# Value rounds of the wide attention blocks placed one unit later, at the even units

## Chip, cores and metric

The kernel runs on one core of a Trainium2 chip. The time is device microseconds (us) of one execution, median of several runs. The engines that matter here are PE (TensorE, matrix products), ACT (ScalarE), DVE (VectorE), POOL (GpSimd) and SP (SyncE, which issues the DMAs).

## What is computed

Four graph layers over 2708 nodes with 128 features, each followed by a residual and a layer norm. The third layer, attention with 128 heads of 8 features over all pairs of nodes, takes nearly all the time, and only it is touched:

```python
q = (x @ Wq.T).reshape(d, n, h)      # d = 128 heads, n = 2708 nodes, h = 8
k = (x @ Wk.T).reshape(d, n, h)
v = (x @ Wv.T).reshape(d, n, h)
a = jnp.einsum('dnh,dmh->dnm', q, k) * scale
a = a + spatial_encoding + edge_encoding      # both are adj here
a = jax.nn.softmax(a, axis=2)
out = jnp.einsum('dnm,dmh->dnh', a, v)
out = out.reshape(n, h * d)
return out @ Wo.T
```

## The kernel before, in words

The attention goes over query blocks: four wide ones of 512 queries (`MAIN`) and two narrow ones of 330 (`REST`). In each block it goes over the 128 heads, two per pass of the loop (`two_heads`, first head j = 0, second j = 1). So there are 512 wide and 256 narrow heads, one after the other. For one head two things run side by side.

**The head's own softmax and sums.** The 2708 keys are 22 tiles of 128, two tiles to a unit, so a head has units 0 to 10 (`UNITS` = 11). PE computes the logits of a unit into one of two pairs of PSUM banks (`psS`, lines 862 to 890); units alternate between the pairs. In an even unit the adjacency is first put into the pair by ACT (`seed`, line 1130), and PE adds two matmuls (L864) to it. In an odd unit PE computes the second tile plainly (first L864), turns the adjacency of the first tile in with four transposes (L888) and adds its logits (second L864), while DVE adds the adjacency to the second tile (`add`, L1472). ACT then takes the exponentials of both tiles (L1152) into `probs`; after exponential u the pair is free, and the seed of unit u + 2 can be written. A value round (`values`, L898) multiplies the exponentials of two units by the values into the one bank `psO`: rounds 0 to 4 take units (0, 1), (2, 3) and so on to (8, 9), round 5 takes unit 10 and is half as long. When all six are done, ACT copies `psO` out (`keep_sums`, L1140), and POOL folds the four row groups of the copy (L1262, L1264). Round 0 of the next head overwrites `psO`, so it must come behind that copy.

**The scores for the maxima of the head two further on.** PE computes 24 score chunks (18 in a narrow head; `score`, L859), three PSUM banks in rotation (`psP`), and DVE reduces each to a maximum (`largest`, L1451). Chunk c + 3 may be written when DVE is through with chunk c. At the end of a head DVE joins the maxima (L1460), POOL splits them, DVE turns them (L1465) and SP moves them to where the logits use them.

**Order.** Every engine works through its instructions in the order in which they are written. In PE's list (lines 926 to 944) each unit is followed by one or two of its score chunks, then by the rounds that `old_rounds` (of the head before) and `rounds_at` (of this head) put at this unit, then by the unit's remaining chunks. `spread` gives unit 0 and unit 5 three chunks and all others two. In DVE's list (lines 1490 to 1511) the addition of odd unit u stands ahead of the maximum of chunk 2, 6, 10, 15 and 19 for u = 1, 3, 5, 7 and 9. In ACT's list (lines 1142 to 1167) each unit has its exponential, after even units the seed of u + 2, after unit 9 the seed of unit 0 of the next head; the copy of the sums of the head before stands behind the seed of unit 2 in wide heads.

Of the kernel before, what the change touches and what calls it, by code (L numbers as in the profile page):

```python
# [46 lines left out]
UNITS = MT // 2  # L47
ROUNDS = (MT + 3) // 4
# [16 lines left out]
def program(nc, x, adj, w0, b0, w1, att_src, att_dst, wq, wk, wv, wo, w3, b3, ident_in, out):  # L65
    ctx = ExitStack()
    with ctx:
# [3 lines left out]
        def sem(name):  # L71
            return ctx.enter_context(nc.semaphore(name))
# [170 lines left out]
        logits, pv_rounds = sem("logits"), sem("pv_rounds")  # L243
        exp_done = [sem(f"exp_done{j}") for j in range(2)]
# [21 lines left out]
        MAIN = Kind(4, 128, 4, 0, 0)  # L266
# [21 lines left out]
        def first_of_block(s):  # L288

            return isinstance(s.k, int) and s.k == 0 and s.j == 0  # L290
# [57 lines left out]
        def pair(j, u):  # L348

            return 2 * ((u + j) % 2)  # L350
# [13 lines left out]
        def chunks_of(s):  # L364

            return [(s, c) for c in range(s.kind.chunks)] if s else []

        def old_rounds(before, u):

            if before.kind is MAIN:  # L370
                return (ROUNDS - 1,) if u == 0 else ()
            return (ROUNDS - 2, ROUNDS - 1) if u == 1 else ()

        def rounds_at(s, u):

            if s.kind is MAIN:
                return {3: (0,), 5: (1,), 7: (2,), 9: (3,), 10: (4,)}.get(u, ())
            return {5: (0, 1), 9: (2, 3)}.get(u, ())

        def spread(n, u):  # L380

            return min(n, -(-u * n // UNITS))
# [307 lines left out]
        def _(pe):  # L690
# [157 lines left out]
            def score(s, c, freed):  # L848
                t, cc = divmod(c, NC)
                r, w = s.kind.rt, chunk(cc)  # L850
                if c == 0:
                    pe.wait_ge(kq_max_in[s.j], 64)
                    pe.sem_inc(kq_max_in[s.j], -64)
                if c == 2:
                    pe.wait_ge(part_done, s.number)
                else:
                    freed[0] += 1
                    pe.wait_ge(taken, freed[0])
                pe.matmul(psP[0:r, c % 3, 0:w], q_max[s.j][0:KQ, t * P:t * P + r], k_max[s.j][0:KQ, cc * CW:cc * CW + w],  # L859
                          start=True, stop=True).then_inc(scored, 1)  # L860
# [8 lines left out]
            def unit(s, u, turn):  # L869
                if is_seeded(u):  # L870
                    pe.wait_ge(seeded, 6 * turn + u // 2 + 1)
                    first = logit(s, u, 0, False)
                    if u == 0:
                        first.then_inc(kq_free, 1)
                    logit(s, u, 1, False).then_inc(logits, 1)
                    return
                if u == 1:
                    pe.wait_ge(exp_done[1 - s.j], UNITS)
                else:
                    pe.wait_ge(exp_done[s.j], u - 1)  # L880
                if u == 5:
                    pe.sem_inc(exp_done[1 - s.j], -UNITS)
                logit(s, u, 1, True).then_inc(plain, 1)
                r = s.kind.rt
                if first_of_block(s):
                    wait_tables(pe, s, u)
                for t in range(s.kind.nt):
                    pe.matmul(psS[:, pair(s.j, u), t * r:(t + 1) * r], adj_natural[0:r, t, u // 2, :], ident[0:r, 0:r],  # L888
                              start=(t == 0), stop=False, is_transpose=True, skip_group_check=True)
                logit(s, u, 0, False).then_inc(logits, 1)  # L890

            def values(s, rnd, tables_leave=False):
                last, w = rnd == ROUNDS - 1, s.kind.w
                half = (w // 2 + 1) // 2 * 2
                for g in range(4):
                    c = 4 * rnd + (g // 2 if last else g)
                    n0, n1 = ((0, half) if g % 2 == 0 else (half, w)) if last else (0, w)
                    mm = pe.matmul(psO[32 * g:32 * g + 32, n0:n1], vpad[s.j][:, c, :], probs[:, c // 2, c % 2, n0:n1],  # L898
                                   start=(rnd == 0), stop=last, skip_group_check=True)
                    if g == 0 and tables_leave:  # L900
                        mm.then_inc(tables_left, 1)
                mm.then_inc(pv_rounds, 1)
# [15 lines left out]
            def two_heads(before, now, then, after):  # L918
                freed = [0]
                for turn, (s, n2) in enumerate(zip(now, then)):  # L920
                    jobs = chunks_of(n2)
                    pe.wait_ge(kq_exp_in[s.j], 64)
                    pe.sem_inc(kq_exp_in[s.j], -64)
                    pe.wait_ge(max_in[s.j], 16)
                    pe.sem_inc(max_in[s.j], -16)
                    for u in range(UNITS):
                        unit(s, u, turn)
                        here = jobs[spread(len(jobs), u):spread(len(jobs), u + 1)]
                        early = 2 if u == 0 and s.kind is MAIN else 1
                        for n, c in here[0:early]:  # L930
                            score(n, c, freed)
                        if before:
                            for rnd in old_rounds(before, u):
                                if u == 0:
                                    pe.wait_ge(exp_done[before.j], UNITS)
                                values(before, rnd, first_of_block(s) and rnd < ROUNDS - 1)
                        if rounds_at(s, u) and 0 in rounds_at(s, u):
                            pe.wait_ge(v_padded, turn + 1)
                        for rnd in rounds_at(s, u):
                            if u == UNITS - 1:  # L940
                                pe.wait_ge(exp_done[s.j], UNITS - 1)
                            values(s, rnd, turn == 1 and after)
                        for n, c in here[early:]:
                            score(n, c, freed)
                    before = s
                if freed[0]:
                    pe.sem_inc(taken, -freed[0])
                pe.sem_inc(seeded, -12)
                pe.sem_inc(v_padded, -2)
# [65 lines left out]
        def _(act):  # L1015
# [121 lines left out]
            def keep_sums(s):  # L1137
                act.wait_ge(o_out[s.j], 16)
                act.sem_inc(o_out[s.j], -16)  # L1139
                act.activation(obuf[s.j][:, 0:s.kind.w], psO[:, 0:s.kind.w], ACT.Copy).then_inc(o_kept, 1)  # L1140

            def two_heads(before, now, then, after):
                for turn, (s, n1) in enumerate(((now[0], now[1]), (now[1], then[0]))):
                    w = s.kind.w
                    for u in range(UNITS):
                        slot = pair(s.j, u)
                        if u == 0:
                            act.wait_ge(pv_rounds, ROUNDS * turn + ROUNDS - 2)
                        act.wait_ge(logits, UNITS * turn + u + 1)
                        if not is_seeded(u):  # L1150
                            act.wait_ge(added, 5 * turn + u // 2 + 1)
                        act.activation(probs[:, u, :, 0:w], psS[:, slot:slot + 2, 0:w], ACT.Exp, scale=2.0)\  # L1152
                            .then_inc(exp_done[s.j], 1)
                        if u in (0, 2, 4, 6, 8):
                            act.wait_ge(exp_done[s.j], u + 1)
                            if first_of_block(s):
                                wait_tables(act, s, u + 2)
                            seed(s, u + 2)
                        if u == (0 if s.kind is MAIN else 2) and before:
                            act.wait_ge(pv_rounds, ROUNDS * turn + ROUNDS)  # L1160
                            keep_sums(before)
                        if u == UNITS - 2 and n1:
                            act.wait_ge(exp_done[s.j], u + 1)
                            if turn == 1 and after:
                                wait_tables(act, n1, 0)
                            seed(n1, 0)
                    before = s
                act.sem_inc(logits, -2 * UNITS)
                act.sem_inc(added, -10)
                act.sem_inc(pv_rounds, -2 * ROUNDS)  # L1170
                if after:
                    act.drain().then_inc(tables_free, 1)
# [408 lines left out]
```

## Time and profile before

| | us |
|---|---|
| median of 3 runs | 14094.0 (14093.82 to 14103.32) |
| profiled execution, device time | 14102.0 |
| its span in the profile | 14100.1 |
| first to last `keep_sums` in wide blocks (511 recorded from 785.7 on) | 785.7 to 10325.9 |
| the same in narrow blocks | 10345.6 to 13838.2 |

In the profile a row names engine, source line, operation, output and input. The idle time in square brackets is that of the engine just before the instruction, with what ended it. Matmuls are pipelined: the distance between starts is what a matmul takes of PE, its recorded duration is longer.

### The profile page before, as it was taken

The numbers are of one execution on the slowest core, as the hardware profiler recorded it, in microseconds if no ns is written. First come the engines' busy times: TensorE is split into PE (matmuls) and PEld (weight loads), VectorE is DVE, ScalarE is ACT, GpSimd is POOL, SyncE is SP. The second block draws the span as 40 slices with busy tenths as digits, with TensorE's granted clock in tenths as the row PEclk, the third lists the DMA queues.
The fourth block names the chain that finished last, engine by engine and source line by source line (L and its number), as shares of the span: only waits on it lengthen the run. The fifth ranks groups of instructions, "written<-read, shape, count | busy, mean of one in ns | idle before, by whom it ended". The sixth has DMA issues, their size and how long they took to land. (4 is left out here: it accounts for less than half of the span.)

```text
span 14100.1 us, 289877 instructions
## 1 busy us (share of the span) xinstructions
PE 13411.9 (95%) x87490; PEld 5732.1 (41%) x87490; DVE 12462.4 (88%) x39683; ACT 12318.1 (87%) x14308; POOL 4830.1 (34%) x9238
## 2 busy tenths in 40 slices
PE   6889999999999999999999999999999999999998
PEld 4333333333333333333333333333344444444445
DVE  3789999999999998999999999999989999899995
ACT  2679999999999999999999999999988888888883
POOL 0023333333333333333333333333333333333331
PEclk8899999999999999999999999999999999999999
DMA  7533333332222223222222322222232222322224
GB/s 259 192 94 60 60 61 61 61 92 57 56 55 55 56 56 86 56 56 56 56 56 56 87 55 56 56 56 56 56 86 73 72 72 73 88 73 73 73 72 142
DMA packets 1192204, 1064.74 MB, mean 76 GB/s; under 512 B 721704, under 2 KB 1017656, under 8 KB 1185256
## 3 DMA queue, kind: packets, MB, share of 16 engines
q1 hardware_dynamic: 1192080, 1063.19, 29.3%
q8 instruction: 66, 1.08, 0.0%
q14 instruction: 58, 0.48, 0.0%
HBM read 967.10 MB, written 107.16 MB: 76 GB/s over the span
## 5 line engine op out<-in xcount | busy, mean ns | idle before, releaser
L1451 DVE CUSTOM_DVE_ANT_0 arena<-psP,arena 128x452 f32<-128x452 f32 (+3 forms) x16896 | 9979.4, 622 | 1155.3 <-PE psP L859 1008.2
L1152 ACT ACTIVATE arena<-psS 128x1024 f32<-128x1024 f32 (+1 forms) x8448 | 7593.8, 916 | 992.1 <-PE psS L864 651.7
L859 PE MATMUL psP<-arena 72*128 72x452 bf16 (+1 forms) x16893 | 5521.1, 362 | 265.6 <-DVE part_max L1451 240.1
L864 PE MATMUL psS<-arena 75*128 75x512 bf16 (+1 forms) x16896 | 5272.2, 356 | 176.4 <-ACT psS L1130 120.2
L1130 ACT ACTIVATE psS<-arena 128x1024 f32<-128x1024 f32 (+1 forms) x4608 | 4272.0, 927 | 203.2 <-DMA arena<-in_adj 53.6
L898 PE MATMUL psO<-arena 128*32 128x512 f32 (+4 forms) x36864 | 4008.3, 522 | 1.4 <-ACT arena L1152 1.2
L859 PEld LDWEIGHTS psP<-arena 72*128 72x128 bf16 (+1 forms) x16893 | 1737.9, 105 | 4408.0 <-DVE part_max L1451 3414.3
L1264 POOL TENSOR_TENSOR arena<-arena 9x512 f32<-9x512 f32 (+1 forms) x2304 | 2621.3, 1138 | 184.7
L1472 DVE TENSOR_TENSOR psS<-psS,arena 128x512 f32<-128x512 f32 (+1 forms) x3840 | 2425.1, 632 | 30.7 <-PE psS L864 29.8
L888 PE MATMUL psS<-ident,arena 128*128 128x128 f32 (+1 forms) x14080 | 2117.0, 268 | 0.0
L864 PEld LDWEIGHTS psS<-arena 75*128 75x128 bf16 x16896 | 1596.2, 99 | 1262.1 <-ACT psS L1130 393.4
L888 PEld LDWEIGHTS psS<-ident,arena 128*128 128x128 f32 (+1 forms) x14080 | 1775.7, 141 | 461.9 <-issue 3.7
L1262 POOL COPY arena<-arena 9x512 f32<-9x512 f32 (+1 forms) x2304 | 1267.9, 550 | 1798.8 <-POOLq L1257 786.8
L898 PEld LDWEIGHTS psO<-arena 128*32 128x32 f32 x36864 | 805.3, 108 | 1680.3 <-issue 1057.6
L1451 DVE DVE_READ_ACCUMULATOR2_ANT part_max<- 128x1 f32 (+1 forms) x16896 | 1402.3, 83 | 0.0
L1239 POOL COPY arena<-arena 128x168 f32<-128x168 f32 x768 | 247.9, 323 | 3005.2 <-DMA arena<-v_tiles 3005.2
L1245 POOL CAST cut_parts<-neg_max 128x4 bf16<-128x4 f32 x768 | 142.3, 185 | 3183.7 <-DVE neg_max L1460 3183.7
L1140 ACT ACTIVATE arena<-psO 128x512 f32<-128x512 f32 (+1 forms) x768 | 405.9, 529 | 1.3 <-ACTq L1139 1.3
L1217 POOL MEMSET arena<- 128x108 bf16 (+6 forms) x12 | 8.4, 697 | 700.1 <-DVE arena L1415 518.8
L742 PE MATMUL psS<-arena 128*128 128x512 f32 (+2 forms) x528 | 212.3, 557 | 17.2 <-DMA arena<-adj_t 11.3
L1247 POOL TENSOR_TENSOR cut_rest<-neg_max,cut_parts 128x4 f32<-128x4 f32 x768 | 153.0, 199 | 62.1
L1251 POOL TENSOR_TENSOR cut_parts<-cut_rest,cut_parts 128x4 bf16<-128x4 f32 x768 | 152.7, 199 | 61.3
(125 smaller groups left out, 2362.5 us busy)
## 6 DMA issues: line engine op xcount, KB each, us to landing
arena<-k_parts SPq DMA_DIRECT2D x1536, 380.8 KB
arena<-in_adj SPq DMA_DIRECT2D x57, 1354.0 KB, 9.5
arena<-q_parts SPq DMA_DIRECT2D x3072, 24.0 KB
arena<-v_tiles SPq DMA_DIRECT2D x768, 88.0 KB, 2.9
arena<-adj_t SPq DMA_DIRECT2D x27, 1536.0 KB
arena<-q_parts SPq DMA_DIRECT2D x1536, 15.5 KB
adj_t<-arena SPq DMA_DIRECT2D x15, 1536.0 KB
q_parts<-arena SPq DMA_DIRECT2D x33, 512.0 KB, 6.1
```

What stands on the lines that cost most here:

```text
L859: pe.matmul(psP[0:r, c % 3, 0:w], q_max[s.j][0:KQ, t * P:t * P + r], k_max[s.j][0:KQ, cc * CW:cc * CW + w], start=True, stop=True).then_in ...
L864: return pe.matmul(psS[:, pair(s.j, u) + x, 0:kind.w].rearrange("p (t n) -> p t n", t=kind.nt), k_exp[s.j][0:KQ + 3, c * P:(c + 1) * P], q ...
L888: pe.matmul(psS[:, pair(s.j, u), t * r:(t + 1) * r], adj_natural[0:r, t, u // 2, :], ident[0:r, 0:r], start=(t == 0), stop=False, is_trans ...
L898: mm = pe.matmul(psO[32 * g:32 * g + 32, n0:n1], vpad[s.j][:, c, :], probs[:, c // 2, c % 2, n0:n1], start=(rnd == 0), stop=last, skip_gro ...
L1130: act.activation(psS[:, slot:slot + 2, 0:w], adj_turned[:, seed_at(u):seed_at(u) + 2, 0:w], ACT.Copy)\
L1140: act.activation(obuf[s.j][:, 0:s.kind.w], psO[:, 0:s.kind.w], ACT.Copy).then_inc(o_kept, 1)
L1152: act.activation(probs[:, u, :, 0:w], psS[:, slot:slot + 2, 0:w], ACT.Exp, scale=2.0)\
L1239: pool.tensor_copy(vpad[s.j][:, 0:T - 1, 0:HD], vraw[s.j][:, 0:T - 1, :])
L1262: pool.tensor_copy(moved_sums, o[32 * g:32 * g + HD + 1, 0:w]).then_inc(fold_step, 1)
L1264: ins = pool.tensor_tensor(sums, sums, moved_sums, ALU.add)
L1451: dve.tensor_tensor_reduce(junk[0:r, c % 3, 0:w], psP[0:r, c % 3, 0:w], adj_rows[0:r, t, cc * CW:cc * CW + w], 1.0, LOWEST, ALU.add, ALU.m ...
L1472: dve.tensor_tensor(psS[:, bank, 0:w], psS[:, bank, 0:w], adj_turned[:, add_at(u), 0:w], ALU.add)\
```

## The change

The rounds of a wide head stand one unit later. Rounds 0 to 3 go from units 3, 5, 7 and 9 to units 4, 6, 8 and 10; round 4 goes from unit 10 to unit 0 of the next head, round 5 from there to unit 1. Since round 5 now ends later, ACT's copy of the sums goes from behind the seed of unit 2 to between the exponential of unit 2 and the seed of unit 4. In narrow heads the rounds stay where they were, and the copy goes from behind the seed of unit 4 to ahead of it. The waits follow: round 4 waits for ten exponentials of the old head at unit 0, the own wait of the former round 4 at unit 10 goes, and ACT's first exponential asks for one round less.

```diff
@@ -368,13 +368,13 @@
         def old_rounds(before, u):
 
             if before.kind is MAIN:
-                return (ROUNDS - 1,) if u == 0 else ()
+                return {0: (ROUNDS - 2,), 1: (ROUNDS - 1,)}.get(u, ())
             return (ROUNDS - 2, ROUNDS - 1) if u == 1 else ()
 
         def rounds_at(s, u):
 
             if s.kind is MAIN:
-                return {3: (0,), 5: (1,), 7: (2,), 9: (3,), 10: (4,)}.get(u, ())
+                return {4: (0,), 6: (1,), 8: (2,), 10: (3,)}.get(u, ())
             return {5: (0, 1), 9: (2, 3)}.get(u, ())
@@ -932,13 +932,11 @@
                         if before:
                             for rnd in old_rounds(before, u):
                                 if u == 0:
-                                    pe.wait_ge(exp_done[before.j], UNITS)
+                                    pe.wait_ge(exp_done[before.j], UNITS - 1)
                                 values(before, rnd, first_of_block(s) and rnd < ROUNDS - 1)
                         if rounds_at(s, u) and 0 in rounds_at(s, u):
                             pe.wait_ge(v_padded, turn + 1)
                         for rnd in rounds_at(s, u):
-                            if u == UNITS - 1:
-                                pe.wait_ge(exp_done[s.j], UNITS - 1)
                             values(s, rnd, turn == 1 and after)
@@ -1145,20 +1143,20 @@
                         if u == 0:
-                            act.wait_ge(pv_rounds, ROUNDS * turn + ROUNDS - 2)
+                            act.wait_ge(pv_rounds, ROUNDS * turn + ROUNDS - 3)
                         act.wait_ge(logits, UNITS * turn + u + 1)
                         if not is_seeded(u):
                             act.wait_ge(added, 5 * turn + u // 2 + 1)
                         act.activation(probs[:, u, :, 0:w], psS[:, slot:slot + 2, 0:w], ACT.Exp, scale=2.0)\
                             .then_inc(exp_done[s.j], 1)
+                        if u == 2 and before:
+                            act.wait_ge(pv_rounds, ROUNDS * turn + ROUNDS)
+                            keep_sums(before)
                         if u in (0, 2, 4, 6, 8):
                             act.wait_ge(exp_done[s.j], u + 1)
                             if first_of_block(s):
                                 wait_tables(act, s, u + 2)
                             seed(s, u + 2)
-                        if u == (0 if s.kind is MAIN else 2) and before:
-                            act.wait_ge(pv_rounds, ROUNDS * turn + ROUNDS)
-                            keep_sums(before)
```

## Rows read from the trace of the kernel before

**Rows 1.** Windows of the wide blocks: span, busy us (instructions) by engine, clock, DMA.

```profile
785.00:10340.00 9555.00, 9315.78 (x58225) 3628.82 (x58227) 8758.10 (x28077) 8874.81 (x9196) 3482.05 (x6129) 1.00 0.26 61
```

**Rows 2.** Groups by line, wide blocks: busy, mean ns, idle before, releaser.

```profile
L859 PE MATMUL psP<-arena 72*128 72x452 bf16 x12249 | 3969.3, 358 | 232.0 <-DVE part_max L1451 230.7
```

**Rows 3.** Line 1140 in the wide blocks: count, ns, first and last start.

```profile
L1140 ACT ACTIVATE arena<-psO x511: 577/578/582, 785.7 to 10325.9; 128x512 f32<-128x512 f32 x171
```

**Rows 4.** Timeline of PE, two wide heads: start, length, engine, line, [idle].

```profile
3006.47 0.38 PE L864 MATMUL psS<-arena 75*128 75x512 bf16 x1
...
3008.84 0.36 PE L859 MATMUL psP<-arena 72*128 72x448 bf16 x1 [0.35 <-DVE part_max L1451]
...
3009.68 0.38 PE L864 MATMUL psS<-arena 75*128 75x512 bf16 x1
...
3010.56 0.35 PE L859 MATMUL psP<-arena 72*128 72x452 bf16 x1
3010.84 1.06 PE L898 MATMUL psO<-arena 128*32 128x512 f32 x8
3011.84 0.36 PE L859 MATMUL psP<-arena 72*128 72x452 bf16 x1
3012.04 0.60 PE L864 MATMUL psS<-arena 75*128 75x512 bf16 x2
3012.47 0.55 PE L859 MATMUL psP<-arena 72*128 72x452 bf16 x2
3012.86 0.38 PE L864 MATMUL psS<-arena 75*128 75x512 bf16 x1
...
3016.31 0.38 PE L864 MATMUL psS<-arena 75*128 75x512 bf16 x1
...
3025.45 0.38 PE L864 MATMUL psS<-arena 75*128 75x512 bf16 x1
...
3028.03 0.39 PE L864 MATMUL psS<-arena 75*128 75x512 bf16 x1
```

**Rows 5.** Timeline of DVE, start of the first of these heads.

```profile
3006.45 0.63 DVE L1451 CUSTOM_DVE_ANT_0 arena<-psP,arena 128x452 f32<-128x452 f32 x1 [0.62 <-PE psP L859]
...
3007.00 0.62 DVE L1451 CUSTOM_DVE_ANT_0 arena<-psP,arena 128x452 f32<-128x452 f32 x1
...
3007.55 0.69 DVE L1472 TENSOR_TENSOR psS<-psS,arena 128x512 f32<-128x512 f32 x1
3008.15 0.62 DVE L1451 CUSTOM_DVE_ANT_0 arena<-psP,arena 128x452 f32<-128x452 f32 x1
```

**Rows 6.** Timeline of ACT, the same two heads.

```profile
3008.34 1.94 ACT L1152 ACTIVATE arena<-psS 128x1024 f32<-128x1024 f32 x2 [0.26 <-DVE psS L1472]
...
3012.67 1.02 ACT L1152 ACTIVATE arena<-psS 128x1024 f32<-128x1024 f32 x1 [0.39 <-PE psS L864]
3013.73 1.03 ACT L1130 ACTIVATE psS<-arena 128x1024 f32<-128x1024 f32 x1
...
3021.33 1.00 ACT L1152 ACTIVATE arena<-psS 128x1024 f32<-128x1024 f32 x1
3022.36 1.03 ACT L1130 ACTIVATE psS<-arena 128x1024 f32<-128x1024 f32 x1
...
3025.52 1.03 ACT L1130 ACTIVATE psS<-arena 128x1024 f32<-128x1024 f32 x1
3026.48 0.58 ACT L1140 ACTIVATE arena<-psO 128x512 f32<-128x512 f32 x1
3026.96 1.93 ACT L1152 ACTIVATE arena<-psS 128x1024 f32<-128x1024 f32 x2
```

**Rows 7.** Timeline of ACT, units 2 to 4 of a narrow head.

```profile
12024.48 0.72 ACT L1130 ACTIVATE psS<-arena 128x660 f32<-128x660 f32 x1
12025.13 0.43 ACT L1140 ACTIVATE arena<-psO 128x330 f32<-128x330 f32 x1
```

**Rows 8.** Timeline of PE, the same stretch of the narrow head.

```profile
12025.26 0.45 PE L864 MATMUL psS<-arena 75*128 75x330 bf16 x2 [0.43 <-ACT psS L1130]
```

## The prediction

> **What bounds the kernel now.** I read the windows of the wide blocks first. There PE is busy 9316 of 9555 us, ACT 8875, DVE 8758, POOL 3482, at full clock [rows 1]: three engines are nearly full, so what decides is the order in which they wait for each other. Line 1140 runs once per head, 511 times from 785.7 to 10325.9, so a wide head takes 9540.2 / 510 = 18.71 us [rows 3].
>
> Then I read PE's timeline, looking only at distances between starts [rows 4]. From unit 3 at 3009.68: 0.88 to the score of the odd unit, 0.28 to the round, 1.00 to the next score, 0.20 to unit 4, 0.43 to its first score, 0.39 for two scores; unit 5 starts at 3012.86. These six pieces fill the 3.18 us without a gap: nothing waits there, PE is the bound. From unit 5 to 7 (3012.86 to 3016.31) it is 3.45, where 3.18 and one score (0.19) make 3.37: 0.08 lost. The real loss stands at the head's start. Units 1 and 2 hold no round before unit 3, so that 0.88 + 0.39 + 0.43 + 0.39 = 2.09 would do. The two heads shown take 3006.47 to 3009.68 = 3.21 and 3025.45 to 3028.03 = 2.58: 1.12 and 0.49 too much, mean 0.805. The releaser is DVE (score at 3008.84, [0.35]; in the stage 230.7 us [rows 2], less than 0.805 x 512 = 412, since recorded matmul lengths cover part of a gap). DVE comes late into the head because it got few scores around rounds 4 and 5, and in the first head of a pair because of a further gap of 0.62 at 3006.45 [rows 5].
>
> **The change, part by part.** No instruction is added or removed but two waits that other waits imply; rounds, seeds, scores are the same, so PE's pure work is too. Only waits change. I go from unit to unit with the pieces above.
>
> *What goes.* Between a head's last score and unit 3 of the next, PE now has rounds 4 and 5 instead of 5 alone: 1.00 plus 0.28 - 0.19 = 1.09 more, while DVE's list there is unchanged. That covers the 0.49 fully and the 1.12 but for 0.03: -0.80 per head. The 0.08 behind unit 5 goes with round 1 from there.
>
> *Unit 4 waits for its seed.* Units 2 and 3 have no round any more, so PE wants unit 4 only 2.09 after unit 2. ACT needs from unit 2: 0.63 to its exponential (3012.04 [rows 4] to 3012.67 [rows 6]), 0.96 to the copy of the sums, which now comes next (as from 3025.52 to 3026.48), 0.48 to the seed (as 3026.48 to 3026.96), 1.03 for the seed [rows 6], and 0.06 for the release: in a narrow head a seed that starts at 12024.48 and takes 0.72 lets unit 4 go at 12025.26 [rows 7, 8]. Sum 3.16, so PE waits 1.07. The narrow heads, which never had rounds at units 2 to 4, show this very wait, [0.43] [rows 8]. Before, round 0 in unit 3 covered it: 2.09 + 1.09 = 3.18, and no copy was in the chain.
>
> That the copy counts in full rests on ACT not overtaking: in the trace it sits between seed and exponentials, both pushed behind it [rows 6]. The Trainium skill (TensorE: Matmul & The Clock Gate, section on the architectural detail of the array) says the same, that the queues of ScalarE and VectorE are strictly first in, first out; the seed then pays for the copy. If a ready seed could pass it, the wait would be 0.59, and the time some 246 us lower.
>
> *Unit 0 of the next head waits for its seed.* It needs the pair that unit 9 used. From unit 9: the addition can start when the first logit matmul is through, 0.38 [rows 4] and a release of 0.04 (an estimate below the 0.06); 0.79 to the exponential (3007.55 [rows 5] to 3008.34 [rows 6]); 1.03 to the seed (3021.33 to 3022.36 [rows 6]); 1.03 and 0.06 as above: 3.33. PE is there after 0.88 + 0.39 for unit 9, now without a round, and 0.43 + 0.28 + 1.00 + 0.20 for unit 10: 3.18. Wait 0.15. Before, rounds 3 and 4 stood between.
>
> *The third score of unit 5 waits for DVE.* Its bank is freed by the maximum of chunk 10, which in DVE's list stands behind the addition of unit 5. From unit 5: 0.42 to the addition, 0.60 to the maximum (3007.55 to 3008.15 [rows 5]), 0.69 to the freed score (3008.15 to 3008.84 [rows 4, 5]): 1.71. PE is there after 0.88 + 0.19 + 0.19 = 1.26. Wait 0.45. Before, round 1 stood in front of it. Units with two scores need the bank of a maximum ahead of the addition, and don't wait.
>
> *Without cost, and what covers it.* Rounds 4 and 5 wait for exponentials 9 and 10, due before unit 1. The copy comes some 2.3 us later against unit 3 (1.59 behind unit 2, so 0.77 behind unit 3; before 1.55 ahead of it, 3026.48 against 3028.03), so POOL's fold, SP's load of the next values behind it and the store of the sums come later. POOL is busy 36% [rows 1], and those values are wanted only at the next head's unit 4. If that cover failed, up to 2.3 x 512 = 1180 us were at stake. The waits of the block changes shift by a unit, five times in all. In narrow heads the copy goes ahead of seed 4, which unit 4 awaits already: at most its 0.43 x 256 = 110 us, at least nothing. I take nothing, as exponential 3, behind both in ACT's list either way, is not moved and gates unit 5.
>
> *Sum.* Gone 0.80 + 0.08, new 1.07 + 0.15 + 0.45 = 1.67: +0.79 per wide head, times 512 = +404 us. The profiled execution took 14102.0 us (span 14100.1), 8 above the median of the runs; on the median: 14094 + 404, about **14498 us**, 2.9% slower.
>
> **Rivals.**
> 1. *Milder* (12%): the waits for seed 4 come, but the wait of unit 5 is absorbed, as a PE that waits at unit 4 lets DVE run ahead: +0.34, 14268 us. Against it: the addition can't start before unit 5's own matmul, however early DVE is.
> 2. *Faster* (12%): the 0.88 goes, and seed 4 is in time. Mechanism: ACT, freed from the clumping at units 9 to 0, comes to unit 2 without backlog, and its chain fits below PE's path. With 0.15 and 0.45 left: -0.28 x 512 = -143, 13951 us. It decides at a wait of 0.28 at unit 4, that is when the chain takes 2.37 instead of 3.16. Against it: the chain starts with unit 2's own logits, so no lack of backlog shortens it.
> 3. *No change* (7%): not PE but a full partner engine sets 18.71, and the waits only move about: 14094 us. By occupancy ACT has 8875 of 9555 us (93%) and loses no work [rows 1]. The Trainium skill (Perfetto Trace Analysis, Identifying the Most-Contended Engine) speaks for it: busy time is no good measure for matmuls, the engine of highest occupancy is the one to improve. By that rule ACT binds, and the time stays. Against it: six PE pieces that meet end to end, while ACT idles [0.39] at 3012.67 [rows 4, 6].
> 4. *Worse* (9%): the new waits come and half of the old ones stay, because DVE enters the head late after all; or the narrow heads pay: +1.19 x 512 or so, 14700 us.
>
> **How the numbers follow.** The forecast has 60%. Its own uncertainty is the 0.04 estimate, the copy (0.48 in the chain or hidden) and the narrow heads, 14250 to 14610. For 8 in 10 the range takes in the milder case and reaches to the worse one: 14240 to 14700. What lies below are the cases of no change and faster, about 2 in 10. A measurement of this kernel can tell about 0.2% from no change. Chances: faster 0.12, within 0.2% 0.07, slower 0.81.
>
> **What would show it.** In the changed profile line 1140 comes every 19.5 us in wide blocks. PE's timeline has a gap ahead of unit 4 with the seed (L1130) as releaser, nearly 1 us, one of 0.1 to 0.2 ahead of unit 0, one ahead of the third score of unit 5 with DVE as releaser, and none at the scores of unit 2. ACT has copy and seed 4 back to back behind exponential 2. The narrow heads keep their period. I am wrong if unit 4 starts 2.1 to 2.4 after unit 2, if the scores of unit 2 still wait, or if PE shows new gaps at the rounds.

## The result and the profile after

| | us |
|---|---|
| before, median of 4 runs | 14096.88 (14093.82 to 14103.32) |
| changed, median of 4 runs | 14542.44 (14532.94 to 14544.56) |
| ratio | 1.0314, 95% interval 1.0302 to 1.0326 |
| predicted | 14498 (14240 to 14700) |
| span of the profiled execution | 14542.6 |

The change costs 446 us, where 404 were forecast. Line 1140, ACT's copy of the sums, is now line 1138. Its line in the wide blocks (count, duration, first and last start; the last one copies the sums of the last wide head):

```profile
L1138 ACT ACTIVATE arena<-psO x512: 588/591/605, 787.2 to 10779.4; 128x512 f32<-128x512 f32 x171
```

That is 9992.2 / 511 = 19.55 us per wide head, against 18.71 in [rows 3]: +0.84, times 512 = 430 us. In the narrow blocks the copies come every 13.78 us (10796.5 to 14282.6, 253 intervals) against 13.75 before: 8 us in all. So nearly everything lies in the wide heads.

The windows of the wide blocks, columns as in [rows 1]:

```profile
785.00:10780.00 9995.00, 9371.13 (x58259) 3654.06 (x58251) 8660.36 (x28088) 8848.64 (x9202) 3481.76 (x6132) 1.00 0.24 59
```

PE, ACT and DVE are busy as long as before, within 1.2% (9316, 8875 and 8758 us [rows 1]), at the same full clock, in 440 us more. The time went into waits. Which ones, the groups by line of the same stretch tell (busy, mean ns, idle before and its releasers):

```profile
L859 PE MATMUL psP<-arena 72*128 72x452 bf16 x12255 | 3895.5, 358 | 151.8 <-DVE part_max L1449 151.8
L864 PE MATMUL psS<-arena 75*128 75x512 bf16 x11246 | 3785.9, 381 | 471.9 <-ACT psS L1128 454.2 <-PEq L925 6.4 <-ACT arena L1150 0.2
...
L1470 DVE TENSOR_TENSOR psS<-psS,arena 128x512 f32<-128x512 f32 x2556 | 1782.9, 698 | 962.8 <-PE psS L864 960.2
```

The logits and the additions in the kernel before, to compare:

```profile
L864 PE MATMUL psS<-arena 75*128 75x512 bf16 x11240 | 3780.3, 380 | 6.7 <-PEq L925 5.2 <-ACT arena L1152 1.1 <-ACT psS L1130 0.4
...
L1472 DVE TENSOR_TENSOR psS<-psS,arena 128x512 f32<-128x512 f32 x2555 | 1775.8, 695 | 2.5 <-PE psS L864 1.9
```

PE's scores wait less for DVE than in [rows 2] (151.8 against 230.7 us), and its logits now wait 454.2 us for ACT's seed (L1128), where it was 0.4. DVE idles 960 us ahead of its additions instead of 2: it is no longer late, it waits for PE. One whole head in PE's timeline, from unit 0 to unit 0 of the next head:

```profile
3025.90 0.59 PE L864 MATMUL psS<-arena 75*128 75x512 bf16 x2
...
3028.01 0.38 PE L864 MATMUL psS<-arena 75*128 75x512 bf16 x1
...
3029.94 0.60 PE L864 MATMUL psS<-arena 75*128 75x512 bf16 x2
3030.38 0.55 PE L859 MATMUL psP<-arena 72*128 72x448 bf16 x2
3030.76 0.38 PE L864 MATMUL psS<-arena 75*128 75x512 bf16 x1
...
3031.64 0.55 PE L859 MATMUL psP<-arena 72*128 72x452 bf16 x2
3033.07 0.60 PE L864 MATMUL psS<-arena 75*128 75x512 bf16 x2 [0.89 <-ACT psS L1128]
...
3034.99 0.38 PE L864 MATMUL psS<-arena 75*128 75x512 bf16 x1
...
3035.87 0.54 PE L859 MATMUL psP<-arena 72*128 72x448 bf16 x2
3036.70 0.36 PE L859 MATMUL psP<-arena 72*128 72x452 bf16 x1 [0.29 <-DVE part_max L1449]
3036.90 0.60 PE L864 MATMUL psS<-arena 75*128 75x512 bf16 x2
...
3042.03 0.38 PE L864 MATMUL psS<-arena 75*128 75x512 bf16 x1
...
3043.29 0.59 PE L864 MATMUL psS<-arena 75*128 75x512 bf16 x2
...
3045.38 0.61 PE L864 MATMUL psS<-arena 75*128 75x512 bf16 x2
```

The three waits stand where they were forecast. Unit 4 (3033.07) comes 1.43 after two scores that take 0.39: 1.04 lost. The third score of unit 5 (3036.70) comes 0.83 after the first two instead of 0.39: 0.44 lost. Unit 10 to the next unit 0 (3043.29 to 3045.38) takes 2.09 instead of 1.91: 0.18 lost. The idle times in brackets, 0.89 and 0.29, times 512 are 456 and 148 us, so the first two waits account for the 454.2 and 151.8 us of the groups. The third shows as a distance alone. Unit 1 to unit 3 (3028.01 to 3030.76) takes 2.75, just what the pieces of [rows 4] add up to with round 5 and its 0.57 in it, and the scores of unit 2 have no gap any more.

ACT's timeline of this head shows the chain to unit 4 and, in the last two rows, that to unit 0 of the next head:

```profile
3030.58 1.02 ACT L1150 ACTIVATE arena<-psS 128x1024 f32<-128x1024 f32 x1 [0.30 <-PE psS L864]
3031.50 0.59 ACT L1138 ACTIVATE arena<-psO 128x512 f32<-128x512 f32 x1
3031.97 1.04 ACT L1128 ACTIVATE psS<-arena 128x1024 f32<-128x1024 f32 x1
...
3043.24 1.02 ACT L1150 ACTIVATE arena<-psS 128x1024 f32<-128x1024 f32 x1 [0.20 <-DVE psS L1470]
3044.29 1.03 ACT L1128 ACTIVATE psS<-arena 128x1024 f32<-128x1024 f32 x1
```

Exponential 2 starts 0.64 after unit 2, the copy 0.92 later, the seed 0.47 later, unit 4 another 1.10 later: 3.13, where 3.16 was worked out. ACT is idle until exponential 2 (0.30), so the chain starts with unit 2's own logits, not with a backlog. Exponential 9 starts 1.21 after unit 9 (3042.03), the seed 1.05 later, unit 0 another 1.09 later: 3.35, where 3.33 was worked out. DVE at unit 5 (3034.99):

```profile
3035.41 0.70 DVE L1470 TENSOR_TENSOR psS<-psS,arena 128x512 f32<-128x512 f32 x1 [0.87 <-PE psS L864]
3036.02 0.62 DVE L1449 CUSTOM_DVE_ANT_0 arena<-psP,arena 128x452 f32<-128x452 f32 x1
```

The addition starts 0.42 after unit 5, the maximum 0.61 later, the third score another 0.68 later: the 1.71 worked out. DVE had been idle for 0.87, so this chain too starts with the unit itself.

### The profile page after: what moved, and what is told of

Read it like the earlier page. It is cut to its first block and busy times, and to the rows that moved or that the text cites. A ratio compares the mean times of both kernels' runs of the same rounds, so it can differ in the third digit from the quotient of the medians.

```text
span 14542.6 us, 289877 instructions
## 1 busy us (share of the span) xinstructions
PE 13439.7 (92%) x87490; PEld 5763.9 (40%) x87490; DVE 12363.0 (85%) x39683; ACT 12265.7 (84%) x14308; POOL 4828.4 (33%) x9238
## 3 DMA queue, kind: packets, MB, share of 16 engines
q8 instruction: 66, 1.08, 0.0%
## 5 line engine op out<-in xcount | busy, mean ns | idle before, releaser
L1449 DVE CUSTOM_DVE_ANT_0 arena<-psP,arena 128x452 f32<-128x452 f32 (+3 forms) x16896 | 9739.0, 620 | 736.7 <-PE psP L859 570.5
L859 PE MATMUL psP<-arena 72*128 72x452 bf16 (+1 forms) x16893 | 5446.5, 362 | 183.5 <-DVE part_max L1449 164.5
L1128 ACT ACTIVATE psS<-arena 128x1024 f32<-128x1024 f32 (+1 forms) x4608 | 4280.4, 929 | 181.0 <-DMA arena<-in_adj 56.7
L859 PEld LDWEIGHTS psP<-arena 72*128 72x128 bf16 (+1 forms) x16893 | 1789.7, 106 | 4351.6 <-DVE part_max L1449 3114.6
L864 PEld LDWEIGHTS psS<-arena 75*128 75x128 bf16 x16896 | 1518.5, 99 | 1960.5 <-ACT psS L1128 1215.5
```

What stands on the lines that cost most here:

```text
L864: return pe.matmul(psS[:, pair(s.j, u) + x, 0:kind.w].rearrange("p (t n) -> p t n", t=kind.nt), k_exp[s.j][0:KQ + 3, c * P:(c + 1) * P], q ...
L1128: act.activation(psS[:, slot:slot + 2, 0:w], adj_turned[:, seed_at(u):seed_at(u) + 2, 0:w], ACT.Copy)\
L1449: dve.tensor_tensor_reduce(junk[0:r, c % 3, 0:w], psP[0:r, c % 3, 0:w], adj_rows[0:r, t, cc * CW:cc * CW + w], 1.0, LOWEST, ALU.add, ALU.m ...
```

## The experiments

**Theory.** PE's path is as full as before; the time is set by what PE waits for at three places: unit 4 for its seed, behind the copy; the third score of unit 5 for DVE; unit 0 for its seed. The old loss at the start of a head is gone. **Rivals.** ACT's total work sets the time and the waits only move about (the rule of occupancy); DVE starves behind rounds wherever they stand; rounds 4 and 5 behind the next head's units are the cost. All times are medians, ratios are to the kernel before on the same chip. Differences in us can lie between runs on different chips; the kernel before has 14097 to 14101 us on them.

**e1, one of the three waits removed.** In the changed kernel:

```diff
-            return min(n, -(-u * n // UNITS))
+            return 13 if (n, u) == (24, 6) else min(n, -(-u * n // UNITS))
```

> The changed kernel, but the third score of unit 5 goes to unit 6, where round 1 stands between two scores. Theory (three waits: unit 4 on its seed, unit 0 on its seed, third score of unit 5 on DVE): unit 5 to unit 6 falls from 1.91 us to about 1.46; against that, up to 0.14 comes back as a later addition of unit 7. Per wide head 0.31 to 0.45 us less, 160 to 230 us in all: 14310 to 14380 us, ratio 1.015 to 1.020 to the kernel before. Rival (ScalarE is full and sets the time, waits only move about): no change, 14540. Rival (DVE starves behind rounds at even units): no gain, or worse, as three scores now stand around one round.

Measured 14387.65 us, 1.0204 (1.0187 to 1.0221): 155 us less, just short of the 160 to 230 expected. Its timeline of PE, units 5, 6 and 7:

```profile
3005.34 0.38 PE L864 MATMUL psS<-arena 75*128 75x512 bf16 x1
...
3006.60 0.60 PE L864 MATMUL psS<-arena 75*128 75x512 bf16 x2
...
3008.74 0.38 PE L864 MATMUL psS<-arena 75*128 75x512 bf16 x1
```

Unit 5 to 6 is 1.26, free of waits, instead of 1.91. The score itself moved to unit 6, which takes 2.14 instead of 1.92: 0.43 gained. Unit 8 to 9 is 0.14 longer (2.08 instead of 1.94), as expected of the later addition of unit 7. PE's scores wait 2.9 us for DVE in all the wide blocks, instead of 151.8. So the wait is real and costs what it was priced at, and DVE does not starve behind the rounds at the even units.

**e2, the copy out of the seed's chain.** ACT's `keep_sums` goes behind the seed of unit 4 and tells PE instead of POOL; PE waits ahead of round 0 and passes the word on:

```diff
                         if rounds_at(s, u) and 0 in rounds_at(s, u):
                             pe.wait_ge(v_padded, turn + 1)
+                            if before:
+                                pe.wait_ge(o_read, 1)
+                                pe.sem_inc(o_read, -1)
+                                pe.sem_inc(o_kept, 1)
...
-                        if u == 2 and before:
-                            act.wait_ge(pv_rounds, ROUNDS * turn + ROUNDS)
-                            keep_sums(before)
...
                             seed(s, u + 2)
+                        if u == 2 and before:
+                            act.wait_ge(pv_rounds, ROUNDS * turn + ROUNDS)
+                            keep_sums(before, o_read)
```

> The changed kernel, but ACT's copy of the sums stands behind the seed of unit 4 instead of ahead of it; PE waits for the copy ahead of round 0 and passes the word on to POOL. Theory: the chain from unit 2 to unit 4 falls from 3.13 us by the copy's 0.42 to 0.48, PE's wait at unit 4 by as much, nothing else is late: 215 to 245 us less, about 14310 us, ratio 1.015. Rival (ScalarE's sum of work sets the time): the same copy is made once per head, so no change, 14540. Rival (the copy is not in the chain, PE waits at unit 4 for DVE): no change either.

Measured 14383.03 us, 1.0200 (1.0183 to 1.0217): 159 us less, where 215 to 245 were expected. ACT's work is the same, so its sum does not set the time. But the copy weighs less than its 0.47: units 2 and 4 here,

```profile
3012.99 0.60 PE L864 MATMUL psS<-arena 75*128 75x512 bf16 x2
...
3015.76 0.61 PE L864 MATMUL psS<-arena 75*128 75x512 bf16 x2 [0.53 <-ACT psS L1132]
```

are 2.77 apart instead of 3.13. A seed right behind its exponential has to wait until that has ended (1.06 in [rows 6]), which in the other order happens during the copy. Taking the copy out makes the step 0.36 shorter, and the head 0.31 (159 / 512).

**e3, one part undone: round 0 back at unit 3.** The copy goes ahead of exponential 2, and round 0 waits for that exponential, and so for the copy:

```diff
-                return {4: (0,), 6: (1,), 8: (2,), 10: (3,)}.get(u, ())
+                return {3: (0,), 6: (1,), 8: (2,), 10: (3,)}.get(u, ())
...
+                            if s.kind is MAIN:
+                                pe.wait_ge(exp_done[s.j], 3)
...
-                        if u == 2 and before:
+                        if u == (1 if s.kind is MAIN else 2) and before:
```

> The changed kernel with one part undone: round 0 back at unit 3 (it now waits for the third exponential, as the copy of the sums goes ahead of exponential 2); rounds 1 to 5 stay one unit later. Theory: PE's path from unit 2 to 4 is again as long as the seed's chain, the wait of 1.04 at unit 4 goes; the step from unit 4 to 6 is now the one without a round, but the wait of the third score of unit 5 already lies in it, so it costs only about 0.05 more. Sum per wide head 18.46 us against 19.52: 540 us less, about 14000 us, ratio 0.993. Rival (rounds 4 and 5 behind the next head's units 0 and 1 are what costs): it stays near 14500. Rival (ScalarE's sum sets the time): 14540.

Measured 14076.29 us, 0.9981 (0.9972 to 0.9991): 466 us less, where 540 were expected. The whole loss is gone, with rounds 4 and 5 still behind the next head's units. From unit 2 to unit 4 it is 3.18 (median over the wide heads), which is PE's own pieces, without a wait. The usual head takes 18.58 instead of the 18.46 worked out, mostly because unit 5 to 6 is 2.05, not 1.96. So the step in which round 0 and the copy stand, which e3 moves together, made the difference between slightly faster and 3% slower; rounds 4 and 5 are not the cost.

**e4, the old loss tested in the kernel before.** Nothing but the order of a score and a round at unit 10:

```diff
-                        early = 2 if u == 0 and s.kind is MAIN else 1
+                        early = 2 if u in (0, UNITS - 1) and s.kind is MAIN else 1
```

> The kernel before, with one line changed: at unit 10 both scores are issued ahead of round 4, so that the head's last score reaches DVE one round earlier. Theory: the 0.49 and 1.12 us that PE loses at units 1 and 2 of a head come from DVE being late behind round 4; the last score comes 1.09 us earlier, which covers them but for 0.03, with every round still in an odd unit or at unit 10: 0.75 to 0.8 us less per wide head, 385 to 410 us, about 13700 us, ratio 0.972. Rival (PE is full, its 97% busy time is work): no change, 14097. Rival (round 4 comes later by a score, and exponential 10 and the seeds behind it are late instead): 0 to 100 us slower.

Measured 13952.03 us, 0.9894 (0.9877 to 0.9910). It beats the kernel before, but by 148 us, not by 385 to 410. The usual wide head now takes 18.36 us, where before the two of a pair took 19.00 and 18.36: the pair's excess of 0.64 is gone, the 0.49 stayed. PE from unit 1 to unit 3, and DVE beside it:

```profile
3025.44 0.38 PE L864 MATMUL psS<-arena 75*128 75x512 bf16 x1
...
3027.80 0.36 PE L859 MATMUL psP<-arena 72*128 72x452 bf16 x1 [0.28 <-DVE part_max L1451]
3028.02 0.39 PE L864 MATMUL psS<-arena 75*128 75x512 bf16 x1
```

```profile
3025.69 0.08 DVE L1451 DVE_READ_ACCUMULATOR2_ANT part_max<- 128x1 f32 x1
3025.86 0.70 DVE L1472 TENSOR_TENSOR psS<-psS,arena 128x512 f32<-128x512 f32 x1
...
3027.14 0.58 DVE L1451 CUSTOM_DVE_ANT_0 arena<-psP,arena 128x452 f32<-128x452 f32 x1
```

It is still 2.58, with DVE on time: it is through with its maxima at 3025.77 and starts the addition at 3025.86, 0.42 after unit 1. So the 0.49 is no lateness from the head before: the last score ahead of unit 3 (3027.80) needs the bank of a maximum (3027.14) that stands behind the addition of unit 1, and that addition waits for unit 1 itself. ACT's chain of this head, from exponential 0 over the seed of unit 2 and the copy to exponential 1, which unit 3 needs, ends at the same place (2.58 in the expectation of e7 below); this run doesn't part the two.

**e7, that chain made shorter.** e4, and the turn of the maxima two maxima later, the copy behind exponential 1 (with the word to PE as in e2):

```diff
-                        if n1 and x == min(3, len(jobs)):
+                        if n1 and x == min(5 if s.kind is MAIN else 3, len(jobs)):
...
-                        if u == (0 if s.kind is MAIN else 2) and before:
+                        if u == (1 if s.kind is MAIN else 2) and before:
```

> The kernel before with the last score ahead of round 4, and two things moved out of the start of a head: the turn of the maxima two maxima later in DVE's list, and the copy of the sums behind exponential 1 instead of ahead of it (PE then waits for the copy ahead of round 0). Question: what is left of the 0.49 us between units 1 and 3, which issuing the last score first did not remove. Theory now: from unit 1's own start DVE needs 0.42 + 0.60 + 0.55 + 0.13 + 0.67 to the last score ahead of unit 3, and ACT, through the copy and exponential 1, needs 2.58 as well; both shortened, DVE's chain ends at 2.45 and ACT's at 2.30, so unit 3 comes 0.12 us earlier, 60 us in all: about 13890 us. Rival (DVE is still late from the head before): no change, 13952. Rival (exponential 2, now behind the copy, makes the seed of unit 4 late): up to 50 us slower than 13952.

Measured 13973.55 us, 0.9909 (0.9892 to 0.9925): no faster than e4, where 13890 was expected. Its PE timeline, units 1, 3, 4 and 5:

```profile
3031.93 0.38 PE L864 MATMUL psS<-arena 75*128 75x512 bf16 x1
...
3034.39 0.38 PE L864 MATMUL psS<-arena 75*128 75x512 bf16 x1
...
3036.75 0.60 PE L864 MATMUL psS<-arena 75*128 75x512 bf16 x2
...
3037.72 0.38 PE L864 MATMUL psS<-arena 75*128 75x512 bf16 x1
```

Unit 1 to 3 is 2.46, the 0.12 less that was worked out from DVE's chain. But unit 4 to 5 is 0.97 instead of 0.82 [rows 4]: unit 5 needs exponential 3, which now comes later by the copy (it starts 0.18 ahead of unit 4, in e4 0.51). So what is left of the loss lies in the chains of the head itself, and the gain is given back two units on, to ACT. DVE's and ACT's chain were shortened together, so what either alone is worth is not shown.

**e5, e6 and e9, one more ACT copy in two places.** In e5 it stands between copy and seed, in e6 behind the seed of unit 6, in e9 where e5 has it, with half the columns:

```diff
+                        if u == 2 and s.kind is MAIN:
+                            act.activation(junk[:, 3, :], woR[:, 0:4, :].rearrange("p h c -> p (h c)")[:, 0:CW], ACT.Copy)
```

> The changed kernel with one more ACT copy per wide head (452 columns, from weights to an unused buffer, so the output is unchanged), put between the copy of the sums and the seed of unit 4. Theory (that chain decides unit 4): PE reaches unit 4 later by the copy's length, about 0.42 to 0.45 us per wide head, 215 to 230 us in all: about 14765 us. Rival (ScalarE's sum of work sets the time): the same +215 to 230 us, here and in the run with the copy elsewhere. Rival (PE is held at unit 4 by something else): no change, 14540.

> The changed kernel with the same additional ACT copy, but behind the seed of unit 6, where ACT is idle for 0.3 us and no seed follows before exponential 6. Theory: exponential 5 comes some 0.1 us later, PE does not wait for it, the time stays within 0 to 50 us of 14542. Rival (ScalarE's sum of work sets the time): +215 to 230 us as in the run with the copy in the chain, about 14765.

> The changed kernel with an additional ACT copy of half the columns (226) between the copy of the sums and the seed of unit 4. The full one (452 columns) made the usual head 0.48 us longer, 246 us in all, but the kernel 555 us slower, with the granted TensorE clock down to 0.97 in the wide blocks. Theory: the seed's chain costs in proportion, about 0.25 to 0.3 us per head, 130 to 155 us, about 14690, as long as the clock stays at 1.00. Rival (the clock falls gradually with every us that PE waits at unit 4): a granted clock of 0.98 to 0.99 and 100 us or more on top, about 14800.

Measured: e6 14544.44 us, 1.0313 (1.0296 to 1.0330), nothing; e9 14685.89 us, 1.0412 (1.0395 to 1.0429), +143; e5 15096.90 us, 1.0715 (1.0696 to 1.0735), +554. e6 has ACT busier by 196 us in the same wide blocks (third of the busy times after PE's, against 8848.64 above):

```profile
785.00:10780.00 9995.00, 9369.16 (x58234) 3649.96 (x58233) 8661.17 (x28079) 9044.85 (x9708) 3482.24 (x6130) 1.00 0.24 58
```

So more work for ACT costs nothing where ACT has slack, and its length where it lies in the seed's chain: ACT's sum does not set the time. e9 is in proportion, 0.28 per head, and within the 130 to 155 us expected; it moves unit 3 to 4 from 2.31 to 2.58 and nothing else. e5 is not, see the last section.

**e8, e1 and e2 together.**

> The changed kernel with both mends at once: third score of unit 5 moved to unit 6, copy of the sums behind the seed of unit 4. Theory: the two waits lie one behind the other on PE's path, so the gains add: 155 and 160 us measured alone, together about 315, 14225 us, ratio 1.009. Rival (both waits share one cause, such as ScalarE being full): together no more than one of them alone, about 14385.

Measured 14339.92 us, 1.0168 (1.0151 to 1.0185): 203 us less than the changed kernel, not 315, and more than either alone. Units 5 and 6 of PE:

```profile
3026.83 0.38 PE L864 MATMUL psS<-arena 75*128 75x512 bf16 x1
...
3028.31 0.60 PE L864 MATMUL psS<-arena 75*128 75x512 bf16 x2
```

and the seeds of ACT ahead of them:

```profile
3023.82 1.03 ACT L1132 ACTIVATE psS<-arena 128x1024 f32<-128x1024 f32 x1
3024.78 0.58 ACT L1142 ACTIVATE arena<-psO 128x512 f32<-128x512 f32 x1
3025.26 1.93 ACT L1154 ACTIVATE arena<-psS 128x1024 f32<-128x1024 f32 x2
3027.22 1.03 ACT L1132 ACTIVATE psS<-arena 128x1024 f32<-128x1024 f32 x1
```

Unit 5 to 6 is 1.48, not 1.26: the seed of unit 6 ends at 3028.25, unit 6 starts at 3028.31. ACT runs from one seed to the next without a pause, 3.40 apart, so with unit 4 earlier the next seed is what comes last. The 0.22 that unit 5 to 6 lacks are 112 us, just what is missing from 315. The two waits share ACT's chain; my expectation that they add was wrong.

## Why the prediction was right, and where not

- *The bound, and the six pieces of PE without a gap.* Right: every interval of the changed head without a wait is the sum of these pieces within 0.03.
- *Unit 4 waits 1.07 for its seed.* 1.04, and the chain is 3.13 against 3.16. e9 makes it longer and moves only that step, e3 takes the wait away. Over-sized was the price given for a seed that passes the copy, 0.48 and 246 us: e2 took 0.36 out of the step and 159 us out of the time. What was wrong is what would be left of the chain without the copy, since the seed then waits for the exponential's end instead.
- *The third score of unit 5, 0.45.* 0.44; e1 isolates it.
- *Unit 0 waits 0.15.* 0.18 behind the first head of a pair, as in the head shown, 0.24 behind the second (medians). The chain is there in the trace (3.35 against 3.33), but no run isolated it. It is one part of the missing 42 us; another is unit 8, 0.03 longer than its pieces, and another the 8 us of the narrow blocks.
- *What goes, 0.80 per head.* The amount is right, the step's mechanism was half wrong. It put the loss down to a DVE that comes late out of rounds 4 and 5. e4 shows that only the pair's 0.64 is lateness, 0.32 on average. The 0.49 lies in chains that start with the head's own units, DVE's with unit 1; it vanished, as the durations say, because round 5 now stands in unit 1 and makes PE's path there 2.75, longer than the chain's 2.58. That the amount came out is in this part luck.
- *The mechanism of the overtaking seed.* In the profile after, the seed starts 0.47 after the copy in the head shown, behind it and not ahead. The Trainium skill (TensorE: Matmul & The Clock Gate, section on the architectural detail of the array) has the queues of ScalarE and VectorE strictly first in, first out; this trace agrees.
- *No cost in the narrow heads and for POOL and SP.* 8 us in the narrow blocks. The seed of unit 4 does come later there (unit 3 to 4 takes 1.73 instead of 1.54, median), but unit 4 to 5 takes 0.72 instead of 1.11, as argued: exponential 3 gates unit 5 either way. No new wait on POOL or SP shows at PE.
- *The rivals.* The milder one falls with the 0.44 at unit 5 and with e1, the faster one with the chain of 3.13 against its limit of 2.37, the worse one with the scores of unit 2, which don't wait, and the 8 us of the narrow blocks. No change falls with the time itself, and its mechanism with e6: ACT took 196 us more in the wide blocks at no cost. The Trainium skill (Perfetto Trace Analysis, Identifying the Most-Contended Engine) would have the engine of highest occupancy improved first, and judges TensorE by other measures than its busy share. ACT is that engine [rows 1], but here occupancy doesn't tell what its work costs: 196 us more cost nothing in e6, and a smaller copy in the chain cost 143 us in e9.

## What to carry to other kernels

Where three engines are nearly full, write down for each step of the pipeline both the path of the fullest engine and the chain through the others; the longer one sets the step, and work that is moved out of a step uncovers its chain. Long filler work such as the rounds here is cover: give each step between two seeds one piece of it, before making steps even. If a consumer starves behind a filler, issue its input ahead of the filler (e4, one line, 1.1%) instead of moving the filler.

## What the runs showed of the hardware that was not expected

In e5 unit 3 to 4 takes 2.77 instead of the changed kernel's 2.31, and the usual wide head 19.99 us instead of 19.52; 0.47 per head would be 241 us. It cost 554, because TensorE's granted clock fell. The windows from 3000 to 5500 us of e5, columns as in [rows 1]:

```profile
3000.00:5500.00 2500.00, 2300.07 (x13865) 878.76 (x13864) 2062.60 (x6685) 2163.97 (x2309) 823.56 (x1458) 0.97 0.22 56
```

and of e9:

```profile
3000.00:5500.00 2500.00, 2311.93 (x14390) 900.46 (x14388) 2140.87 (x6941) 2221.48 (x2398) 860.64 (x1516) 1.00 0.23 58
```

In e5 PE waits 1.50 us at unit 4 instead of 1.31 in e9 and 1.04 in the changed kernel. Two heads of e5 in PE's timeline, each from unit 4 on:

```profile
3014.06 1.02 PE L864 MATMUL psS<-arena 75*128 75x512 bf16 x2 [1.35 <-ACT psS L1128]
3014.88 0.58 PE L859 MATMUL psP<-arena 72*128 72x452 bf16 x1
3015.39 1.94 PE L898 MATMUL psO<-arena 128*32 128x512 f32 x8
...
3035.65 0.60 PE L864 MATMUL psS<-arena 75*128 75x512 bf16 x2 [1.35 <-ACT psS L1128]
3036.09 0.36 PE L859 MATMUL psP<-arena 72*128 72x452 bf16 x1
3036.38 1.06 PE L898 MATMUL psO<-arena 128*32 128x512 f32 x8
```

and the windows of e5 around these two places:

```profile
3014.00:3017.50 3.50, 3.44 (x12) 0.61 (x13) 0.81 (x4) 3.00 (x4) 3.12 (x4) 0.52 0.72 179
...
3035.00:3040.00 5.00, 4.06 (x24) 1.56 (x24) 3.43 (x12) 4.50 (x5) 4.50 (x5) 1.00 0.63 170
```

After the same gap, the first head goes on at half the speed (0.82 from unit 4 to its first score instead of 0.44, the round 1.94 instead of 1.06) at a granted clock of 0.52, the second at full speed and 1.00. The clock falls from 2.4 to 1.2 GHz in some heads only: of 511 intervals between the fourth units, 171 are over 20.5 us and average 21.85, the others 19.99. That is 171 x 1.86 = 318 us, of which some 20 lie at the changes of block, as in the changed kernel; the other 300 are nearly all that e5 costs beyond 241. In the trace's record of the granted clock, 166 of the 168 stretches at the lower level in the wide blocks begin within 0.6 us after the start of a unit 4, so it is this wait that goes ahead of the fall; in which heads it falls, the runs don't show. In e9, after 1.31 us, it stayed at 1.00. A wait ahead of TensorE can thus cost more than its length, as here, where one more copy made the step 0.46 longer and cost 1.08 us per head (554 / 512).
